# Inverse roots of a fused embedding, retention and MoE kernel: from ScalarE and VectorE to a power on POOL

## What was changed

Each layer norm's variance gets its epsilon on VectorE (new tile `ve`, in place of ScalarE's deviation `sd`), POOL raises it to the power -0.5 (`root`), and VectorE goes on with the product of mean and root. In the retention norm ScalarE still reads the variance from PSUM, with `Identity` in place of `Sqrt`, and POOL raises the 128x276 tile to -0.5 in place (`y2_root`). The new pieces stand at fixed places in POOL's order; the two weight subtractions of the shared expert (`lower(0, 0, 0)` and `lower(0, 1, 0)`), first in it before, now stand behind the first two roots and behind the first retention root.

```diff
--- before.py
+++ after.py
@@ -167,6 +167,7 @@
             return sb(name, shape, dt, at=slots[2])
 
         eps = late_sb("eps", [P, 1])
+        mhalf = late_sb("mhalf", [P, 1])
         tick = late_sb("tick", [1, 5])
         img = sb("img", [QR, C, PATCH * HW], at=slots[0])
         img_p = sb("img_p", [QR, C, PATCH * HW], at=slots[0])
@@ -203,7 +204,7 @@
         x2T = late_sb("x2T", [P, KD, GS])
         lg = late_sb("lg", [S, B, E])
         lns = {n: {k: late_sb(f"{n}_{k}s", [S, GB] + w) for k, w in
-                   (("st", [6]), ("mv", [2]), ("sd", []), ("r", []), ("nmr", []), ("tick", []))} for n in ("lt", "lx", "l2")}
+                   (("st", [6]), ("mv", [2]), ("ve", []), ("r", []), ("nmr", []), ("tick", []))} for n in ("lt", "lx", "l2")}
 
         befo = late_sb("befo", [S, B, E])
         mx = late_sb("mx", [S, B])
@@ -296,7 +297,7 @@
             "h_in ysh_in gathered gathered_late sum1 sum2 sum3 late_out out_st").split()
         s = {n: sem(n) for n in names}
         for n in lns:
-            for k in ("st", "mv", "sd", "r", "nmr"):
+            for k in ("st", "mv", "ve", "r", "nmr"):
                 s[f"{n}_{k}"] = sem(f"{n}_{k}")
 
         x_in = a["x"]
@@ -417,6 +418,7 @@
         @block.gpsimd
         def _(pool):
             pool.memset(zero[:, :], 0.0).then_inc(s["zero_set"], 1)
+            pool.memset(mhalf[:, :], -0.5)
             pool.memset(eps[:, :], EPS).then_inc(s["eps_set"], 1)
             pool.memset(tokT_all[:, :, :, 0:1], 0.0)
             pool.memset(tokT[:, :, :, :], 0.0).then_inc(s["col_set"], 1)
@@ -431,6 +433,16 @@
             n = MAXR - E
             pool.dma_start(ys[(EARLY + E) * ROWS:, :].rearrange("(c p) d -> p c d", p=P),
                            zero[:, :].unsqueeze(1).to_broadcast([P, n, D])).then_inc(s["zero_y"], 16)
+
+            def root(name, n, g):
+                l = lns[name]
+                pool.wait_ge(s[name + "_ve"], g + 1)
+                pool.tensor_tensor(l["r"][0:n, :], l["ve"][0:n, :], mhalf[0:n, :].to_broadcast([n, GB]), ALU.pow)\
+                    .then_inc(s[name + "_r"], 1)
+
+            def y2_root(g):
+                pool.wait_ge(s["sdT_ok"], g + 1)
+                pool.tensor_tensor(sdT[:, :], sdT[:, :], mhalf[:, :].to_broadcast([P, GS]), ALU.pow).then_inc(s["rinv_ok"], 1)
 
             def residual_bias(g):
                 pool.wait_ge(s["ht_ok"], g + 1)
@@ -452,14 +464,26 @@
                 pool.tensor_tensor(h[0:NC, bass.ds(g * GB, GB), :], tok[:, :, :],
                                    bet_b[:, :].unsqueeze(1).to_broadcast([NC, GB, D]), ALU.add).then_inc(s["ht_ok"], 1)
 
+            root("lt", NC, 0)
+            root("lx", S, 0)
             lower(0, 0, 0)
+            root("lt", NC, 1)
+            x4(1)
+            root("lx", S, 1)
+            residual_bias(0)
+            y2_root(0)
             lower(0, 1, 0)
-            x4(1)
-            residual_bias(0)
             with pool.Fori(1, NG - 1) as i:
+                root("lt", NC, i + 1)
+                root("l2", S, i - 1)
                 x4(i + 1)
+                root("lx", S, i + 1)
                 residual_bias(i)
+                y2_root(i)
+            root("l2", S, NG - 2)
             residual_bias(NG - 1)
+            y2_root(NG - 1)
+            root("l2", S, NG - 1)
 
             pool.wait_ge(s["rows_ok"], 1)
             pool.wait_ge(s["xn2_cp"], 16 * NG)
@@ -789,11 +813,6 @@
 
         @block.scalar
         def _(act):
-            def deviation(name, n, g):
-                l = lns[name]
-                act.wait_ge(s[name + "_mv"], g + 1)
-                act.activation(l["sd"][0:n, :], l["mv"][0:n, :, 1], ACT.Sqrt, bias=eps[0:n, :]).then_inc(s[name + "_sd"], 1)
-
             def norm(name, src, dst, done, n, g):
 
                 l = lns[name]
@@ -876,7 +895,7 @@
             def y2_deviation(g):
                 act.wait_ge(s["var_mm"], g + 1)
                 act.wait_ge(s["zn_ok"], g)
-                act.activation(sdT[:, :], pV[:, 1, 0:GS], ACT.Sqrt, bias=eps[:, :], scale=1.0 / D).then_inc(s["sdT_ok"], 1)
+                act.activation(sdT[:, :], pV[:, 1, 0:GS], ACT.Identity, bias=eps[:, :], scale=1.0 / D).then_inc(s["sdT_ok"], 1)
 
             def y3(g):
                 act.wait_ge(s["zn_ok"], g + 1)
@@ -931,10 +950,8 @@
             split_hi(0, 0)
             split_hi(0, 1)
             act.wait_ge(s["txt_in"], 16)
-            deviation("lt", NC, 0)
             x4(0)
             embedded(0, 2, pS, (GB, B), tokT_all[:, 0, GB:B, 1:NC], "emb_act")
-            deviation("lx", S, 0)
             x5(0)
             x6(0)
             act.wait_ge(s["vec_ok"], 1)
@@ -944,15 +961,11 @@
             act.wait_ge(s["emb_dve"], 1)
 
             def step(i, first=False, last=False):
-                deviation("lt", NC, i + 1)
                 x4(i + 1)
                 y1(i, 0)
                 y1(i, 1)
                 if not first:
-                    deviation("l2", S, i - 1)
-                if not first:
                     y5(i - 1)
-                deviation("lx", S, i + 1)
                 y1(i, 2)
                 if not first:
                     y6_transposed(i - 1)
@@ -977,7 +990,6 @@
             act.wait_ge(s["xn2_st"], 16)
             load_rows(0)
             y1(NG - 1, 0)
-            deviation("l2", S, NG - 2)
             y1(NG - 1, 1)
             y5(NG - 2)
             y1(NG - 1, 2)
@@ -991,7 +1003,6 @@
             y3(NG - 1)
             gelu(0, 0)
             gelu(1, 0)
-            deviation("l2", S, NG - 1)
             y5(NG - 1)
             x_hi(1, pX)
             act.wait_ge(s["xn2_st"], 16 * (NG - 1))
@@ -1065,11 +1076,11 @@
                 for b in range(GB):
                     last = dve.bn_aggr(l["mv"][0:n, b, :], l["st"][0:n, b, :])
                 last.then_inc(s[name + "_mv"], 1)
+                dve.wait_ge(s[name + "_mv"], g + 1)
+                dve.tensor_scalar(l["ve"][0:n, :], l["mv"][0:n, :, 1], EPS, None, ALU.add).then_inc(s[name + "_ve"], 1)
 
             def recip(name, n, g, with_mean=True):
                 l = lns[name]
-                dve.wait_ge(s[name + "_sd"], g + 1)
-                dve.reciprocal(l["r"][0:n, :], l["sd"][0:n, :]).then_inc(s[name + "_r"], 1)
                 if with_mean:
                     dve.wait_ge(s[name + "_r"], g + 1)
                     dve.scalar_tensor_tensor(out=l["nmr"][0:n, :], in0=l["mv"][0:n, :, 0], scalar=-1.0,
@@ -1193,8 +1204,6 @@
                                          in1=rT[:, :, :], op0=ALU.mult, op1=ALU.add).then_inc(s["cen_ok"], 1)
 
             def y2_scale(g):
-                dve.wait_ge(s["sdT_ok"], g + 1)
-                dve.reciprocal(sdT[:, :], sdT[:, :]).then_inc(s["rinv_ok"], 1)
                 dve.wait_ge(s["rinv_ok"], g + 1)
                 dve.tensor_tensor(rT[:, :, :], rT[:, :, :], sdT[:, :].unsqueeze(1).to_broadcast([P, KD, GS]), ALU.mult)\
                     .then_inc(s["zn_ok"], 1)
```

## What the kernel has to compute

```python
# tokens: 16 images, 36 patches of 16x16x3 each, D = 256
h = concat(cls, patches @ W + b) + pos                # 37 rows per image
h = layernorm(h) * gamma + beta                       # "lt", inverse root of var + 1e-5
h = concat(h, txt)                                    # 37 + 32 = 69 rows per image
x = layernorm(h)                                      # "lx"
Q, K, V = x @ Wq + bq, x @ Wk + bk, x @ Wv + bv       # 16 heads of 16
r = (Q @ K.T / 4 * decay_mask) @ V                    # retention, no softmax
n = (r - mean(r)) * rsqrt(var(r) + 1e-5) * ga + ba    # the retention norm, over 256 features
h = h + (n * sigmoid(x @ Wg + bg)) @ Wo + bo
x = layernorm(h)                                      # "l2"
e = argmax(x @ Wr)                                    # one of 8 experts
h = h + geglu(x, shared) + geglu(x, expert e)         # 256 -> 1024 -> 256
```

## The kernel as it stood

| | before |
|---|---|
| median of the timed runs | 479.97 us |
| profiled execution: its time | 478.75 us |
| its span | 476.9 us |
| mean granted TensorE clock | 0.866 |
| PE busy | 361.4 us (76%) |
| DVE (VectorE) busy | 225.7 us (47%) |
| ACT (ScalarE) busy | 175.6 us (37%) |
| POOL (GpSimd) busy | 151.9 us (32%), 66 instructions |
| chain that ended last | PE 42%, DVE 14%, POOL 10%, DMA 10%, ACT 8%, issue 8% |

### Profiler output for the unedited kernel

One profiled execution on the slowest core, in us unless ns is written; L12 is line 12 of the kernel. 1 busy time (PEld: TensorE's weight loads), 2 busy tenths in 40 slices (PEclk: granted clock), 3 DMA queues, 4 the chain that ended last, 5 costly groups with the idle time before them and its releaser, 6 DMA issues.

```text
span 476.9 us, 7529 instructions
## 1 busy us (share of the span) xinstructions
PE 361.4 (76%) x2293; PEld 293.8 (62%) x2294; DVE 225.7 (47%) x436; ACT 175.6 (37%) x300; POOL 151.9 (32%) x66
## 2 busy tenths in 40 slices
PE   0039187597499479778388999299999799979992
PEld 0036065374376267555377888288888688868882
DVE  0033626567736925835136335043546463653545
ACT  0215324333444343324354232254633553643230
POOL 0024200300110110010001772767639726673042
PEclk9999778599579659759599999779999899989998
DMA  8799500000010010040321224587376837381044
GB/s 121 142 281 374 201 0 2 0 2 0 29 44 1 3 68 11 9 149 14 113 66 45 72 68 24 189 285 232 124 250 198 284 118 251 134 301 33 23 135 144
DMA packets 34709, 54.14 MB, mean 114 GB/s; under 512 B 3770, under 2 KB 27664, under 8 KB 34692
## 3 DMA queue, kind: packets, MB, share of 16 engines
q1 hardware_dynamic: 28508, 44.64, 30.8%
q0 software_dynamic: 3232, 5.50, 4.4%
q10 hardware_dynamic: 2952, 3.79, 2.3%
HBM read 42.41 MB, written 10.34 MB: 111 GB/s over the span
## 4 chain that ended last, share of the span: by engine, by line
PE 42%; DVE 14%; POOL 10%; DMA 10%; ACT 8%; issue 8%; SPq 4%; ACTq 3%; POOLq 0%; DVEq 0%
PE pS L496 21%; PE pV L496 13%; POOL w_parts L448 5%; POOL xs L468 4%; PE pT L496 4%; DMA raw<-in_W 3%; ACT xn L802 3%; DVE pr L1179 3%; DMA row_d<-rows_sb 2%; PE pT L734 2%; DMA bo_b<-in_bo 2%; ACTq L898 2%; SPq L321 2%; POOL yg L486 1%; DMA raw<-in_w1s 1%
## 5 line engine op out<-in xcount | busy, mean ns | idle before, releaser
L448 POOL TENSOR_TENSOR w_parts<-raw,w_parts 128x2048 f32 (+1 forms) x20 | 100.3, 5037 | 52.2 <-ACT w_parts L831 52.2
L496 PE MATMUL pS<-w_parts,xT_hi 128*128 (+1 forms) x352 | 103.1, 417 | 17.4 <-DVE xT_lo L1109 17.4
L496 PEld LDWEIGHTS pS<-w_parts,xT_hi 128*128 128x128 f32 x352 | 67.0, 200 | 31.0 <-issue 18.6
L496 PE MATMUL pV<-w_parts,hT_hi 128*128 (+1 forms) x352 | 67.2, 289 | 1.0 <-DVE hT_lo L1121 1.0
L922 ACT ACTIVATE gl<-pS 128x512 f32<-128x512 f32 x44 | 26.2, 596 | 89.8 <-PE pS L496 89.7
L496 PE MATMUL pS<-w_parts,xT_lo 128*128 (+1 forms) x176 | 56.9, 405 | 0.0
L496 PEld LDWEIGHTS pV<-w_parts,hT_hi 128*128 128x128 f32 x352 | 53.6, 189 | 1.3 <-DVE hT_lo L1121 1.2
L1116 DVE TENSOR_TENSOR hid<-pS,gl 128x512 f32<-128x512 f32 x44 | 30.2, 686 | 45.2 <-ACT gl L922 45.2
L831 ACT ACTIVATE w_parts<-raw 128x2048 f32 (+1 forms) x20 | 38.3, 1914 | 31.9 <-DMA raw<-in_W 23.1
L496 PE MATMUL pV<-w_parts,hT_lo 128*128 (+1 forms) x176 | 49.1, 279 | 0.0
L1121 DVE TENSOR_TENSOR hT_lo<-pT,hT_hi 128x512 fp32r<-128x512 f32 x44 | 30.1, 686 | 29.6 <-ACT hT_hi L1007 27.9
(11 more groups left out here) (167 smaller groups left out, 531.2 us busy)
## 6 DMA issues: line engine op xcount, KB each, us to landing
raw<-in_W SPq DMA_DIRECT2D x24, 1024.0 KB, 5.2
ys<-y_sb SPq DMA_DIRECT2D x20, 128.0 KB, 2.4
xr<-xs SPq DMA_DIRECT2D x19, 128.0 KB
raw<-in_w1s SPq DMA_DIRECT2D x2, 1024.0 KB, 7.7
raw<-in_w2s SPq DMA_DIRECT2D x2, 1024.0 KB, 9.4
raw<-in_w3s SPq DMA_DIRECT2D x2, 1024.0 KB, 12.8
xs<-zero POOLq DMA_DIRECT2D x1, 2048.0 KB, 12.8
img<-in_x SPq DMA_DIRECT2D x6, 288.0 KB, 9.9
```

Of the source, the lines that this page charges most:

```text
L448: pool.tensor_tensor(lo, raw[m][:, :], hi.bitcast(F32), ALU.subtract).then_inc(s["w12_lo"], 1)
L496: return pe.matmul(o, l, r, start=start, stop=stop)
```

## Measured

Change in run time: +39.5%.

The changed kernel took 669.41 us, the median of 10 runs (665.24 to 670.79), against 479.99 us of 10 runs before: ratio 1.395, 95% interval 1.391 to 1.398, so 189.4 us slower. The prediction was 487 us, with a range to 500.

The account below looks back on a forecast made before the run. It took the attention stage's alternating TensorE, VectorE and ScalarE chain, with VectorE also waiting for POOL, as the bound: 480 - 3.6 - 1.2 + 4.4 + 4.5 + 4 - 0.7, about 487 us, range 474 to 500.

Parts of the forecast that it names:

- the term for the power: Retention norm: power over 276 columns, guessed at 10 ns per column, about 2.9 us with hand-over, so +1 us per group.
- The direction: Whole kernel: slower by over 0.5% had chance 0.70, within 0.5% 0.12, faster by over 0.5% 0.18.
- The held products: Attention stage: weight subtractions behind the `lx` root and first retention root hold VectorE's two-SBUF-operand products, about +4.4 and +4.5 us.
- The gains: Attention stage and gate: first norm starts earlier, about -3.6 us; gate no longer swaps tables, -1.2 us.
- The token norm: First norm, `lt`: no square-root table load, root ahead of weight subtractions; starts near 47.3 instead of 50.86, about -3.6 us.
- The gate's table load: Gate: tables no longer swapped; the first load held TensorE, idle 1.46 us for the gate: -1.2 us.
- Small roots: Layer norms: small roots cost about what they replace; earlier `lx` norms return about 1 us, last `l2` root adds some 0.3.

## Looking back

### Why the prediction was wrong

**The main cause.** Most of the measured 189 us is POOL's power over the 128x276 retention tile. It takes 44.35 us, the reciprocal that it replaced 1.88, and it stands four times on the chain that everything behind it waits for: 4 x 42.47 = 169.9 us. With this power alone added to the kernel before, the time was 661.2 us; with a plain product of the same shape in its place in the changed kernel it was 492.0; with the power over half of the columns it was 578.1.

**The step that failed** is the term for the power. The prediction said that no row showed a power, guessed 10 ns per column, and so put the retention norm at +1 us per group. A column costs 159 ns, 16 times the guess and some 70 times the 2.2 ns of POOL's subtraction. The range went wrong with it: 500 us as its upper end allowed for about twice the guess, though nothing in the trace bounded the operation from above. The direction was right; the size was off by a factor of 27 (7 us against 189).

**TensorE's clock was left out.** A stall does not cost only its own length. Before, the output projection followed other matmuls and ran at a granted clock of 1.00 (2.4 GHz), 3.6 to 3.7 us each time. In the changed kernel it follows some 42 to 47 us of idle and takes 5.2 to 6.6 us, 23.8 in all against 14.6, so +9.2 us. With the power alone added, it took 25.5 us at a granted clock of about 0.56, so mostly at the lower of its two levels (1.2 GHz), and powers and projections together, 169.8 + 10.9 us, come within 0.1 us of the measured 180.6. So close a match is partly chance, since that kernel's experts' stage was 3.1 us longer too.

**The held products were right.** The prediction said that each of the two weight subtractions, started right behind a root, would hold VectorE's product of two SBUF operands, for 4.4 and 4.5 us. In the changed kernel they lasted 4.46 us (0.16 before) and 5.02 (0.73 before), so +4.3 each. The Trainium skill's page "SBUF — State Buffer", section "SBUF: two separate sides", says that VectorE with two SBUF inputs and GpSimd take one shared pair of ports for a whole instruction, whichever starts first, and that the other side blocks until then. The trace agrees: the subtraction started 0.06 us ahead of the small product, and the product ended within 0.1 us of the end of the 4.50 us subtraction, while the reciprocal of the retention norm, with one operand, kept its 1.88 us beside such a subtraction in the kernel with a plain product in the power's place.

**A third hold was overlooked.** The residual add (2.34 us on POOL) now follows the `lx` root in the second group, and VectorE's product beside it took 2.30 us. Before, it ran from 88.59 to 90.93 us, beside the statistics with their one operand, and was over when the product came at 91.06; a root that the add has to let pass puts it right beside the product.

**Two holds went away.** The prediction had no term for this. In each of the two passes of the loop, VectorE's product for the FFN norm (`l_nmrs`) took 2.18 us in the kernel before, beside POOL's add into `h`. In the changed kernel it takes 0.15 us and starts just ahead of that add. The first pass, before and then after (start us, us, engine, line, operation, idle):

```profile
122.37 2.33 POOL L452 TENSOR_TENSOR h<-tok,bet_b 37x1024 f32 x1 [31.44 <-DVE tok L1142]
122.55 2.18 DVE L1075 SCALAR_TENSOR_TENSOR l_nmrs<-l_mvs,l_rs 69x4 f32<-69x4 f32 x1
```

```profile
180.51 0.15 DVE L1086 SCALAR_TENSOR_TENSOR l_nmrs<-l_mvs,l_rs 69x4 f32<-69x4 f32 x1
180.53 2.35 POOL L464 TENSOR_TENSOR h<-tok,bet_b 37x1024 f32 x1 [0.52 <-DVE tok L1153]
```

From the token norm's product to the retention deviation the two passes take 22.1 and 21.5 us, before 23.9 and 24.1: 4.4 us less in all, of which 4.1 are the two products.

**The gains were too high.** The token norm was to start 3.6 us earlier. From the end of its statistics to ScalarE's first use it took 4.6 us before and 1.6 after, so 3.0 us earlier: the small power itself is 1.04 us. The gate's table load, -1.2 us in the sum, stayed: the gate's function differs from what ran before it, so its table is loaded once in any case, at 77.06 us, and TensorE idles the same 1.46 us. ScalarE's table loads fell from 13 to 3; the first of the ten that went was the token norm's, on the path and part of the 3.0 us, and nearly all of the others had lain in idle time of ScalarE, ahead of a wait.

**Small roots did not come out even.** The prediction had them at about the price of what they replace. A power over four columns takes 1.01 us, square root and reciprocal took 0.30 and 0.17. With only the small roots on POOL, and its subtractions first as before, the kernel took 488.7 us against 480.6. That kernel keeps the square root in the retention norm, whose table load (1.28 us) then falls between the keys and the deviation, and the residual add still holds the `lx` product of its second group for 2.30 us, so the 8 us are not the roots' alone.

**What stays open.** Powers 169.9, projections 9.2 and the three holds 4.3 + 4.3 + 2.1 add up to 189.8 us. The token norm's 3.0 us and the 4.4 us of the loop's two passes come off. The experts' stage alone grew by 5.7 us, from 239.5 to 245.2, at a granted clock of 0.92 in place of 0.95, with the same instructions in it. That makes 188.1 us. The profiled executions, of which all these figures are, lie 193.6 us apart (spans of 476.9 and 670.5), so some 5.5 us are assigned to nothing, the price of the small powers among them. No run separates these shares, nor shows why the clock was lower in the experts' stage.

### What to carry to other kernels

When a change moves work to an operation of which the trace has no row, the rate of another operation on that engine does not price it (here it was off by a factor of about 70); time it on its real shape before placing it, and let the range be as wide as that ignorance. Here a price of 159 ns per column is bearable at 4 columns (1.0 us) and ruinous at 276. Ask also what POOL does right after the instruction that VectorE waits for: a pass that starts at that moment holds VectorE's two-operand instruction to its end, so put long POOL passes where VectorE has one operand, or one of its two in PSUM. In the kernel before, the 37x1024 addition of the embedding, with one operand in PSUM, took 1.22 us beside a subtraction and 1.21 without one.

### What the runs showed of the hardware

- POOL's power, fp32 with one exponent of -0.5 for all elements, costs 0.4 us plus 159 ns per column: 1.01 us at 4 columns on 37 as on 69 partitions, 22.37 at 138, 44.35 at 276, the long calls alike within 0.1%. A product of the same 128x276 took 0.65.
- The Trainium skill's page "GPSIMD Engine Reference", section "4.1 Engine selection", puts elementwise add, multiply and max on GpSimd at about twice VectorE's time. The trace agrees for the subtraction: 4.5 us on POOL for 128x2048, 2.29 on VectorE. The power is 68 times the product on POOL itself (44.35 / 0.65), so that ratio can't be carried over to it.
- A held instruction does not have to be large: with only the small roots on POOL, a product of 69x4 on VectorE took 6.75 us beside two POOL passes that followed on each other, and got no turn between them.
